# Harmonic table and harmonics moved beside two scatters, keys read as small words, maxima merged at the end

**Profiler page.** The page is one execution under the profiler, slowest core; times in us unless marked ns, Lnnn a source line. Parts: engine busy times, 40 slices in busy tenths (PEclk is TensorE's granted clock), DMA queues, the critical chain, the costliest instruction groups (busy, mean ns, idle before and its releaser), DMA issues. The chain is left out here.

```text
span 28996.2 us, 556439 instructions
## 1 busy us (share of the span) xinstructions
PE 16995.3 (59%) x126962; PEld 14071.6 (49%) x126963; DVE 14106.0 (49%) x37142; ACT 10256.8 (35%) x24615; POOL 19992.3 (69%) x21448
## 2 busy tenths in 40 slices
PE   0000610588766677743333367777777777777777
PEld 0000300466522267733333357767667667677677
DVE  7700320688788865522222245545545455455455
ACT  0000000255433344433333334444444444444444
POOL 0776776366566667757777767777777777777777
PEclk9999755555599976655555579989999999999899
DMA  2114113788611144411121132222222222222222
GB/s 96 32 29 32 27 28 65 230 240 240 176 25 25 25 99 125 125 27 26 26 26 26 26 57 69 67 68 69 66 69 69 66 69 69 66 69 69 66 69 65
DMA packets 3127093, 2113.65 MB, mean 73 GB/s; under 512 B 2037459, under 2 KB 2626549, under 8 KB 3116567
## 3 DMA queue, kind: packets, MB, share of 16 engines
q1 hardware_dynamic: 2279528, 1072.10, 16.1%
q0 software_dynamic: 736448, 837.95, 12.1%
q10 hardware_dynamic: 109680, 190.99, 1.8%
HBM read 1679.95 MB, written 419.35 MB: 72 GB/s over the span
## 5 line engine op out<-in xcount | busy, mean ns | idle before, releaser
L2060 POOL DMA_INDIRECT e_got<-round_table,e_ring x9384 | 8980.6, 957 | 3140.3 <-issue 3036.9
L2311 DVE SCALAR_TENSOR_TENSOR e_spread<-e_ring,e_nodes,e_got 128x128 f32 x18816 | 5558.7, 353 | 5634.7 <-SPq L2026 2828.5
L2193 PE MATMUL e_outer_ps<-e_ring,e_spread 128*128 x37632 | 5693.5, 299 | 2855.8 <-DVE e_spread L2311 2772.5
L2193 PEld LDWEIGHTS e_outer_ps<-e_ring,e_spread 128*128 128x128 f32 x37632 | 5023.0, 208 | 3397.7 <-issue 3394.9
L2088 ACT ACTIVATE e_outer<-e_outer_ps 128x516 f32<-128x516 f32 x4704 | 2828.4, 601 | 6590.3 <-PE e_outer_ps L2193 6520.8
L1048 POOL DMA_INDIRECT g_got<-second_table,g_index x3232 | 3091.3, 956 | 932.0 <-issue 742.0
L1873 PE MATMUL g_sums<-g_load,g_hot 128*128 128x64 f32 x6464 | 1566.9, 424 | 2570.0 <-DVEq L1905 2549.1
L2204 PE MATMUL e_turn_ps<-ident,e_outer 128*128 128x128 f32 x18816 | 3044.5, 288 | 0.0
L2099 ACT ACTIVATE e_turned<-e_turn_ps 128x512 f32<-128x512 f32 x4704 | 2785.3, 592 | 73.3 <-PE e_turn_ps L2204 63.2
L1873 PEld LDWEIGHTS g_sums<-g_load,g_hot 128*128 128x128 f32 x6464 | 1439.2, 328 | 2697.7 <-issue 2676.3
L2204 PEld LDWEIGHTS e_turn_ps<-ident,e_outer 128*128 128x128 f32 x18816 | 2415.4, 151 | 0.4
(11 more groups left out here) (397 smaller groups left out, 25084.7 us busy)
## 6 DMA issues: line engine op xcount, KB each, us to landing
e_ring<-edges_by_node SPq DMA_DIRECT2D x2346, 272.0 KB
e_got<-round_table,e_ring POOLq DMA_INDIRECT x9384
edge_hidden<-h_hidden ACTq DMA_DIRECT2D x404, 256.0 KB, 2.8
a_inner<-edge_hidden SPq DMA_DIRECT2D x404, 256.0 KB
g_got<-second_table,g_index POOLq DMA_INDIRECT x3232
s_rows<-edge_attr SPq DMA_DIRECT2D x284, 176.0 KB
edges_by_src<-pad ACTq DMA_DIRECT2D x16, 2020.0 KB, 35.0
edges_by_dst<-pad ACTq DMA_DIRECT2D x16, 2020.0 KB, 51.4
```

The costliest lines, as they stand in the source:

```text
L2060: g_.indirect_dma_start(got[:, u, :], None, k.round_table, bass.IndirectOffsetOnAxis(ap=index, axis=0)).then_inc(landed[q], 16)
L2193: last = t_.matmul(outer_ps[:, to:to + FULL], spread[n % 4][:, x, :], ring[:, bass.ds(at[x], 1), 0:FULL].rearrange("p a f -> p (a f)"), st ...
L2311: last = v.scalar_tensor_tensor(spread[n % 4][:, x, :].rearrange("p (j i) -> p j i", j=NEAR), ends.unsqueeze(2).to_broadcast(wide), nodes[ ...
```

**Old kernel.**

- time, median of 3 runs: 28969.17 us (28964.27 to 28971.25)
- profiled execution: 28998.04 us, span 28996.2 us
- mean granted TensorE clock: 0.785
- busy: POOL, PE, DVE, ACT: 19992.3, 16995.3, 14106.0, 10256.8 us

**Reference program.**

```
layer 0:  Y = 16 real spherical harmonics of edge_attr_3 / |edge_attr_3|
          msg = h[src][:, :, None] * Y[:, None, :]            # 32 x 16 for an edge
          x = x + segment_sum(msg, dst).reshape(n, 512) @ W + b
layer 1:  e = leaky_relu(a_src[:, src] + a_dst[:, dst] + c)    # 4 heads
          seg_max = segment_max(e.T, src);  e = exp(e - seg_max.T[:, src])
          att = e / segment_sum(e.T, src).T[:, src]
          x = x + mean over heads of segment_sum(att * hp[:, dst], src) + bias
layer 2:  gated messages in both directions; layer 3: edge-conditioned messages, 6 GRU steps
```

**Change tried.** The stages `read_sorted` and `harmonic_table` are gone. The table is made inside the first scatter: once DVE has ranked, PE transposes h in 7 groups, ACT copies them out between its turns 39 and 40, PE makes 49 products, DVE copies each to `wide`, SP stores 7 pieces, one in each of turns 45 to 51. Y, `other` and `neglo` of the target order are made inside the second scatter, before the plan: SP loads the sorted rows whole, 16 pieces, DVE computes (new function `harmonics`) with a square root by ACT, one in each of ACT's turns 1 to 16, and SP stores Y. The 32 attributes are now fetched by ACT there, and SP stores the plan as soon as it is made. In `harmonic_layer` ACT copies Y a chunk ahead. At its end SP issues two DMAs that load the 4 key words of each row of the source order, 16 bytes at a time (`key_words`), and the maxima make `other` and `neglo` of that order from them, 13 turns' worth at first and the rest after turn 4. `keep` is gone from the maxima: `m_best` of all tiles is kept, 4 scans over the 1616 tiles at the end run the maximum along the tiles of a block, and 49 copies take the last tile of each block.

```diff
@@ refine_load @@
-        rows = k.edges[s].rearrange("(p t) w -> p t w", p=P)
-        n = k.NT // 8
-        for c in range(8):
-            sp.dma_start(f.words[:, c * n:(c + 1) * n, :], rows[:, c * n:(c + 1) * n, 0:4]).then_inc(f.words_in, 16)
+    rows = k.edges[s].rearrange("(p t) w -> p t w", p=P)
+    out = k.harm_dram.rearrange("p (t j) -> p t j", j=NY)
+    n = k.NT // f.C
+    for c in range(n + 1):
+        if c < n:
+            if c >= 2:
+                sp.wait_ge(f.used, c - 1)
+            sp.dma_start(f.rows[c % 2], rows[:, c * f.C:(c + 1) * f.C, :]).then_inc(f.rows_in[c % 2], 16)
+        if c >= 1:
+            sp.wait_ge(f.harm_made, c)
+            sp.dma_start(out[:, (c - 1) * f.C:c * f.C, :], f.harm[(c - 1) % 2]).then_inc(f.harm_stored[(c - 1) % 2], 16)
@@ harmonics (new), called first in refine_rank @@
+    for c in range(n):
+        h, at = c % 2, slice(c * C, (c + 1) * C)
+        r, harm = f.rows[h], f.harm[h]
+        dve.wait_ge(f.rows_in[h], 16 * (c // 2) + 16)
+        v.tensor_copy(k.other[s][:, at], r[:, :, W_SRC])
+        step(v.tensor_scalar(k.neglo[s][:, at], r[:, :, W_DLO], -1.0, None, ALU.mult))
+        raw = r[:, :, W_A3:W_A3 + 3]
+        step(v.tensor_tensor(sq, raw, raw, ALU.mult))
+        step(v.tensor_reduce(t[:, :, 0], sq, AXX, ALU.add))
+        v.tensor_scalar(t[:, :, 0], t[:, :, 0], 1e-24, None, ALU.max).then_inc(f.squared, 1)
+        dve.wait_ge(f.rooted, c + 1)
...
+        last.then_inc(f.harm_made, 1)
+        dve.wait_ge(f.harm_made, c + 1)
@@ sort_edges: SyncE @@
-            sp.wait_ge(cleared, 2)
-            if not s:
-                refine_load(k, sp, f)
-            with sp.Fori(0, turns) as i:
+            def fetch(i):
                 for h in range(2):
                     sp.wait_ge(free, 2 * i + h + 1)
                     sp.dma_start(rows[h][:, :, W_A32:W_A32 + D],
...
             if s:
+                sp.wait_ge(cleared, 2)
+                with sp.Fori(0, KEEP) as i:
+                    fetch(i)
+                out = rows_of(k.harm_table)
+                for g in range(k.NG):
+                    fetch(KEEP + g)
+                    sp.wait_ge(taken, (g + 1) * k.G)
+                    sp.dma_start(out[:, g * k.G:(g + 1) * k.G, :], wide[:, :, :]).then_inc(kept, 16)
...
             else:
+                refine_load(k, sp, f)
                 refine_store(k, sp, f)
@@ sort_edges: VectorE @@
                 place_key(k, dve, Steps(dve, steps), 0, tiles, counted, summed, numbered, table)
+                dve.sem_inc(ranked, 1)
+                for b in range(k.NB):
+                    dve.wait_ge(multiplied, b + 1)
+                    if b % k.G == 0 and b:
+                        dve.wait_ge(kept, 16 * (b // k.G))
+                    v.tensor_copy(wide[:, b % k.G, :], product_ps[:, :]).then_inc(taken, 1)
@@ sort_edges: ScalarE @@
                         act.wait_ge(sent[h], EACH * i + base[h])
-                        act.sem_inc(free, 1)
+                    if s:
+                        if not opening:
+                            act.sem_inc(free, 1)
+                    else:
+                        act.dma_start(rows[h][:, :, W_A32:W_A32 + D],
+                                      main[:, bass.ds(i * (2 * C) + h * C, C), :]).then_inc(attr_in[h], 16)
                     pack(h, bass.ds(i * (2 * C) + h * C, C), C)
...
+                for g in range(k.NG):
+                    act.wait_ge(turned, g + 1)
+                    a_.activation(flat[:, g * k.G * P:(g + 1) * k.G * P], turned_ps[:, 0:k.G * P], ACT.Copy).then_inc(flattened, 1)
...
+                for i in range(1, n + 1):
+                    turn(i)
+                    act.wait_ge(f.squared, i)
+                    a_.activation(f.t[:, :, 0], f.t[:, :, 0], ACT.Sqrt).then_inc(f.rooted, 1)
@@ harmonic_layer: SyncE, behind its loop @@
             each_turn(sp, 0, k.TURNS, turn)
+            keys = k.edges[0].rearrange("(p t) w -> p t w", p=P)
+            with nc.allow_non_contiguous_dma(reason="the first words of rows are read"):
+                for done, at in ((k.first_keys_in, slice(0, k.AHEAD)), (k.keys_in, slice(k.AHEAD, k.NT))):
+                    sp.dma_start(k.key_words[:, at, :], keys[:, at, 0:4]).then_inc(done, 16)
@@ harmonic_layer: ScalarE @@
+            def show_harmonics(i, q):
+
+                act.wait_ge(multiplied, i * Q + (q + Q - 1))
+                act.wait_ge(loaded[q], 32 * i + 32)
+                nc.scalar.activation(harm_ps[q % 2][:, 0:U * NY], harm[q][:, :, :].rearrange("p u j -> p (u j)"), ACT.Copy).then_inc(spread, 1)
...
                     one_hot_away(k, s, c, hot[q], near)
-                    act.wait_ge(multiplied, c + (Q - 1))
-                    act.wait_ge(loaded[q], 32 * i + 32)
-                    nc.scalar.activation(harm_ps[q % 2][:, 0:U * NY], harm[q][:, :, :].rearrange("p u j -> p (u j)"), ACT.Copy).then_inc(spread, 1)
...
                     one_hot_of(k, hot[q]).then_inc(made, 1)
+                    if not (last and q == Q - 1):
+                        show_harmonics(*((i, q + 1) if q < Q - 1 else (i + 1, 0)))
@@ attention_maxima: VectorE @@
-                v.tensor_reduce(best[q % 2][:, h * HALF * HEADS:(h + 1) * HALF * HEADS],
+                v.tensor_reduce(best[:, bass.ds(c * U + h * HALF, HALF), :].rearrange("p u h -> p (u h)"),
...
-            def keep(i, q):
-
-                c = i * Q + q
-                at = blocks_of(k, dve, s, c)
-                dve.wait_ge(taken, c * PAIRS + 2 * PAIRS)
-                for u in range(U):
-                    to = k.most[:, bass.ds(at[u], 1), :].rearrange("p a h -> p (a h)")
-                    v.tensor_tensor(to, to, best[q % 2][:, u * HEADS:(u + 1) * HEADS], ALU.max).then_inc(kept, 1)
-                    dve.wait_ge(kept, c * U + (u + 1))
...
+            def read_keys(at):
+                v.tensor_copy(k.other[s][:, at], k.key_words[:, at, W_DST]).then_inc(keys_made, 1)
+                v.tensor_scalar(k.neglo[s][:, at], k.key_words[:, at, W_SLO], -1.0, None, ALU.mult).then_inc(keys_made, 1)
...
+            dve.wait_ge(k.first_keys_in, 16)
+            read_keys(slice(0, k.AHEAD))
...
             turn(0, first=True)
-            each_turn(dve, 1, k.TURNS, turn)
+            each_turn(dve, 1, 5, turn)
+            dve.wait_ge(k.keys_in, 16)
+            read_keys(slice(k.AHEAD, k.NT))
+            each_turn(dve, 5, k.TURNS, turn)
...
-            keep(k.TURNS - 1, Q - 1)
+            run = k.key_words[:, :, :].bitcast(F32)
+            for h in range(HEADS):
+                step(v.tensor_tensor_scan(run[:, :, h], same[:, :], best[:, :, h], 0.0, ALU.mult, ALU.max))
+            for b in range(0, k.NB, k.G):
...
+                for j in range(k.G):
+                    last = v.tensor_copy(k.most[:, b + j, :], run[:, bass.ds(at[j], 1), :].rearrange("p a h -> p (a h)"))
@@ build @@
-            read_sorted(k)
-            harmonic_table(k)
+            k.key_words = sb("key_words", [P, k.NT, 4])
             harmonic_layer(k)
```

More of the change, by code:

```diff
@@ L282, in place_tiles @@
     T1 = k.TC + 1
-    part = sb("part", [P, T1], I32)
-    rank, low = sb("rank", [P, T1]), sb("low", [P, T1])
-    scanned = sb("scanned", [P, T1])
+    k.work = sb("work", [P, max(4 * T1, k.NP)])
+    rank, low, scanned = (k.work[:, n * T1:(n + 1) * T1] for n in range(3))
+    part = k.work[:, 3 * T1:4 * T1].bitcast(I32)
     count = sb("count", [P, k.NB])
@@ L432, in refine_tiles @@
     big = sb("big", [P, 6 * slot])
-    f.words = big[:, 0:4 * NT].rearrange("p (t w) -> p t w", w=4)
+    f.C = NT // Q // Q
+    f.rows = [big[:, h * f.C * ROW:(h + 1) * f.C * ROW].rearrange("p (t w) -> p t w", w=ROW) for h in range(2)]
     f.kind, f.keep, f.of_block, f.mask0, f.mask1, f.along = (big[:, n * slot:n * slot + NT] for n in range(6))
@@ L440, in refine_tiles @@
     f.place, f.ends = sb("place", [P, NT]), sb("ends", [P, NT])
+    assert NY * f.C == NT and 2 * f.C * ROW + NT <= 6 * slot and 15 * f.C <= NT
+    f.harm = [what.rearrange("p (t j) -> p t j", j=NY) for what in (big[:, 2 * f.C * ROW:2 * f.C * ROW + NT], f.place[:, :])]
+    f.vec, f.sq, f.cross = (f.ends[:, n * 3 * f.C:(n + 1) * 3 * f.C].rearrange("p (t w) -> p t w", w=3) for n in range(3))
+    f.t = f.ends[:, 9 * f.C:15 * f.C].rearrange("p (t w) -> p t w", w=6)
     f.part, f.blk_i = sb("part", [P, NT], I32), sb("blk_i", [P, k.BC * P], I32)
@@ L547, in refine_rank @@
     start, first, of_kind = f.start, f.first, f.of_kind
-    dve.wait_ge(f.words_in, 128)
-    step(v.tensor_copy(low, f.words[:, :, W_DLO]))
-    step(v.tensor_copy(k.other[s][:, 0:NT], f.words[:, :, W_SRC]))
+    harmonics(k, dve, f, step)
+    step(v.tensor_scalar(low, k.neglo[s][:, :], -1.0, None, ALU.mult))
     step(v.tensor_scalar(padding, low, 0.0, None, ALU.is_lt))
@@ L781, in _ @@
             turn(0, opening=True)
-            with act.Fori(1, turns) as i:
-                turn(i)
+            if s:
+                with act.Fori(1, FLATTEN) as i:
+                    turn(i)
```

(24 more changed lines are left out.)

270 lines of the change are left out of this document (110 added, 160 removed).

**Outcome.** Change in run time: -3.5%.

The changed kernel takes 27959.72 us, median of 4 runs (27951.41 to 27966.47), against 28966.72 for the kernel before, median of 4 (28958.56 to 28971.25): ratio 0.9653, 95% interval 0.9636 to 0.9669. Its profiled execution took 27966.47 us (span 27964.0), 1031.6 less than that of before.

| stretch | before, us | after, us | measured | predicted |
|---|---|---|---|---|
| first scatter, to its last issue's end | 2727.20 | 2722.96 | −4 | +5 |
| from there to the second scatter's first issue | 139.1 | 27.8 | −111 | −116 +15 |
| second scatter, first to last issue | 2079.7 | 2122.0 | +42 | +30 |
| to the harmonic layer's first gather | 454.9 | 7.8 | −447 | −447 |
| first gather to last product | 2381.7 | 2203.8 | −178 | −224 |

The account below looks back on a forecast made before the run. Bounds were waits at the scatters' edges, a ring of waits in the harmonic loop and DVE in the maxima. Terms summed to −1014 us, 27,984 for the profiled execution, 29 above the median, so 27,955; range 27,730 to 28,280.

Parts of the forecast that it names:

- Start of the second scatter: First fetch issued by ACT, first issue at 2750: −116 us; row loads ahead of that fetch: +15 (0 to 15).
- Y beside the scatter: Second scatter: DVE's 131 us beside POOL's issues cost 0.21 us per us, +30 us (0 to 131).
- Stages gone: Between second scatter and harmonic layer: 453 us of stages replaced by about 6 us, −447 us.
- The table: First scatter: harmonic table made beside it, ACT's copies delaying POOL at most 10 us once, +5 us (0 to 30).
- The harmonic loop: Harmonic layer: Y copied ahead leaves a one-chunk ring of 5.17 us; 5.30 a chunk instead of 5.85, −224 us.
- Key words: Harmonic layer's end: SP issues the two key loads for about 113 us, holding the block's end, +75 us (0 to 110).
- Rival E: Layer's end: issuing does not hold the block's end, or keys land beside score tables; term 6 is 0, 27,880; chance 0.12.
- The maxima: Maxima loop without `keep`: DVE 4.27 us a chunk, POOL the bound at 5.06, −352 us (−393 to −270).
- Rival A: Harmonic loop gets no faster, something else already at 5.85 us, as DMA landing gathers late: +224, 28,179; chance 0.12.
- B: Second scatter's first 16 turns: row loads delay the fetches, 5 us each, 160 more: 28,115; chance 0.12.
- C: Maxima: PE's clock falls to 0.50, PE takes 7.9 us a chunk, +1140: 29,095; chance 0.02.
- D: Layer's end: key loads run on one DMA engine, SP issues 1810 us: 29,650; chance 0.02.

Follow-up runs that it names:

- join2: ScalarE's loop in the harmonic layer holds 2 turns instead of 4, against the changed kernel; 27898.02 us.
- shifted: 14 more of ScalarE's turns in the second scatter written out instead of looped, moving all later code, against the changed kernel; 27891.88 us.
- no_ahead: Y is copied where it was before, not a chunk ahead, against the changed kernel; 28232.4 us.

**Why the prediction came out right, point by point.**

The forecast was 27,955 us and the time 27,960; the sum of the stretches was met to 2 us. That is luck: the harmonic loop came out 46 us worse than forecast and the second scatter 12, against 30 better behind the loop, 10 at the second scatter's start, 9 in the first scatter and 7 in the maxima.

1. *Start of the second scatter:* right. Of the 15 us for row loads ahead of the first fetch at most 5 were there (−111, against −116 without and −101 with them); the first issue came at 2750.75. No run tested this part by itself.
2. *Y beside the scatter:* the sum was near (+42 against +30 and 15), its parts were not. VectorE's share is some 17 us, at a rate of 0.13, not 0.21, if all that the issues grew by is put down to it; what delayed a fetch was not the row loads but, as far as the trace shows, the plan's small stores, 24.6 us once. I had put those down as free, "issued when made, beside the scatter". This rests on the trace; no run took the stores away.
3. *Stages gone:* −447, as predicted.
4. *The table:* it cost nothing; ScalarE's copies and the stores fitted.
5. *The harmonic loop:* the ring of 5.17 us was read rightly (5.16 measured), and that it would be next. The failed step is "a little above the largest ring for queues that full": the loop came out at 5.43, not 5.30, and not for the DMA queues. join2 and shifted show a reload of ScalarE's code, 62 and 68 us of the kernel's time, for which the prediction had no term. Without it, in shifted, a chunk takes 5.23.
6. *Key words:* half right. The pieces need about the time that was predicted (the second load landed 128.6 us behind its issue), but the step "SP issues for about 113 us" was wrong: two large loads were issued in 21.45 us, SyncE was free ahead of the block's end, and what is next on the queue paid, 45 us instead of 75. By the prediction's own sign, "if the hold of the key loads is not near 113 us", this step is wrong, and that 45 us in another place stood in for its 75 is luck. Rival E's first condition, that issuing does not hold a block's end, was not put to the test; its second came true, the keys landed beside the score table's stage, but the term did not fall to 0.
7. *The maxima:* −359 against −352, GpSimd the bound as predicted, but by less than was thought. VectorE has 4.86 us a chunk (1961.60/404), not 4.27, beside GpSimd's 5.11 (2065/404). The step that took off 1.07 us a chunk as busy time was wrong: the row spans four maxima and the gaps between them. The maxima's own time was 265.3 us in the whole loop before, 0.66 a chunk, and VectorE's busy time fell by 195 us in all, not by 432. It did no harm because GpSimd was still the slower. The stated lower bound, −393, does not follow from 5.06 either: with the same 45 us at the two ends it is −368. VectorE's 75.5 us of stalls before, which went with the code being fetched, had no place in the reckoning.

Rival A is out (the loop got faster, and no_ahead shows by what), B too (GpSimd waited long for one fetch only, long after the row loads), and C and D did not come: PE's clock is 0.99 in the maxima's row, and the key loads held SyncE for 21 us, not 1810.

**What to carry to other kernels.**

Code put in or taken out in one stage can slow a loop in a later one, or free it: look for a short stall once in each pass of a loop and count the instruction packets in its stretch before and after. A row that merges several short operations spans the gaps between them too: read busy time from the group's own line. A load of many small pieces is paid by whatever is issued behind it on the same queue, so give it a queue on which nothing follows that someone waits for. When a ring of waits is cut, write the next ring out with its numbers first; the ring was right here to 0.01 us, though the loop was not.

**What the runs showed of the hardware that was not expected.**

A loop of ScalarE of 299 instructions a pass was fetched again in each pass, 5 packets of 8 KB and some 4 us of stall, at one place in the code, and not at another behind 14 more written-out turns, where a pass costs 1.1 us. On VectorE, in the maxima of the kernel before, such a pass cost 3.1 us. SyncE was freed 21.45 us after it began to issue 206,848 pieces of 16 bytes in two DMAs, but the landing of the second took 128.6 us, and a third DMA on that queue was held for 45.08 us, while one from ScalarE was issued in 0.39.
